# First ten tiles transposed by TensorE instead of the DMA, loads in another order, values kept in accumulator slots

**Profile.** One profiled execution on the slowest core, in us unless ns is written; L12 is line 12 of the kernel. 1 busy time (PEld: TensorE's weight loads), 2 busy tenths in 40 slices (PEclk: granted clock), 3 DMA queues, 4 the chain that ended last, 5 costly groups with the idle time before them and its releaser, 6 DMA issues.

```text
span 2218.8 us, 34600 instructions; the slowest of 8 cores (2198.1 to 2218.8 us)
## 1 busy us (share of the span) xinstructions
PE 2044.6 (92%) x10280; PEld 991.0 (45%) x10386; DVE 1513.8 (68%) x2198; ACT 1140.0 (51%) x1589; POOL 498.5 (22%) x856
## 2 busy tenths in 40 slices
PE   1997999999999999999999656999999999999998
PEld 0443444444444444444444322555555555555553
DVE  3145555487754677636676789789789789788782
ACT  0222233576756588778873775444444444444430
POOL 1000000364413454024450353010101101101111
PEclk9998999999999999999999998999999999999999
DMA  9898999999999799999977320120211111111112
GB/s 198 227 214 232 224 206 276 323 327 317 328 299 312 256 314 313 314 316 323 298 251 237 115 87 34 48 63 21 54 54 39 54 54 39 54 49 39 39 60 74
DMA packets 183843, 392.77 MB, mean 177 GB/s; under 512 B 82566, under 2 KB 91094, under 8 KB 177000
## 3 DMA queue, kind: packets, MB, share of 16 engines
q1 hardware_dynamic: 147736, 278.29, 42.0%
q10 hardware_dynamic: 34048, 91.27, 11.1%
q0 software_dynamic: 1872, 20.97, 6.2%
HBM read 308.03 MB, written 86.02 MB: 178 GB/s over the span
## 4 chain that ended last, share of the span: by engine, by line
PE 65%; DMA 17%; DVE 7%; issue 6%; ACT 3%; POOL 1%; DVEq 0%; SPq 0%; ACTq 0%; POOLq 0%
PE ps L1005 26%; PE ps L1058 18%; PE ps L1020 16%; DMA vr<-v_dram 6%; PE ps L991 4%; DMA v_dram<-gr 3%; DMA wf<-w_prep 3%; DVE cv L647 1%; DMA x1T<-pr 1%; DMA gate_t<-gate_prep 1%; DVE hs L775 1%; DMA x1T<-x_dram 1%; DVE cv L626 1%; DMA gate_t<-gw_dram 1%; ACT gr L834 1%
## 5 line engine op out<-in xcount | busy, mean ns | idle before, releaser
L1005 PE MATMUL ps<-gate_t,x1T 128*128 128x512 bf16 x4513 | 995.9, 380 | 28.1 <-DMA gate_t<-gate_prep 10.3
L1005 PEld LDWEIGHTS ps<-gate_t,x1T 128*128 128x128 bf16 x4608 | 450.7, 98 | 571.1 <-issue 34.2
L1020 PE MATMUL ps<-k3w,m_t 128*128 128x386 bf16 (+1 forms) x2816 | 513.7, 327 | 65.5 <-DVE cv L647 65.0
L1058 PE MATMUL ps<-m_t,hs 128*128 128x512 fp8e4 x2048 | 489.3, 379 | 0.0
L834 ACT ACTIVATE gr<-ps 128x1024 bf16<-128x1024 f32 x288 | 289.3, 1015 | 308.4 <-PE ps L1005 236.2
L861 ACT ACTIVATE cv<-ps,cw_s 128x384 f32<-128x384 f32 (+1 forms) x352 | 200.8, 570 | 435.5 <-PE ps L1020 435.5
L1020 PEld LDWEIGHTS ps<-k3w,m_t 128*128 128x128 fp8e4 x2816 | 272.9, 99 | 295.4 <-issue 108.1
L621 DVE TENSOR_TENSOR pr<-gr,vr 128x1024 bf16<-128x1024 bf16 x256 | 176.0, 688 | 280.8 <-ACT gr L834 232.0
L626 DVE SCALAR_TENSOR_TENSOR cv<-ps,cw_s,cv 128x384 f32<-128x384 f32 (+1 forms) x352 | 210.6, 598 | 147.7 <-ACT cv L861 146.7
L1058 PEld LDWEIGHTS ps<-m_t,hs 128*128 128x128 bf16 x2048 | 200.0, 98 | 205.5
L641 DVE TENSOR_TENSOR acc<-acc,pr 128x1024 f32<-128x1024 f32 x224 | 272.5, 1216 | 0.0
(11 more groups left out here) (101 smaller groups left out, 1417.3 us busy)
## 6 DMA issues: line engine op xcount, KB each, us to landing
vr<-v_dram SPq DMA_DIRECT2D x288, 256.0 KB, 10.5
wf<-w_prep SPq DMA_DIRECT2D x128, 512.0 KB, 12.0
gate_t<-gw_dram SPq DMA_DIRECT2D x27, 2048.0 KB, 12.6
gate_t<-gate_prep POOLq DMA_DIRECT2D x9, 2048.0 KB, 19.9
gw_dram<-gate_t ACTq DMA_DIRECT2D x9, 2048.0 KB, 17.3
xt<-x_tm SPq DMA_DIRECT2D x32, 512.0 KB, 7.7
x_dram<-acc ACTq DMA_DIRECT2D x32, 512.0 KB, 8.6
xt<-x_dram SPq DMA_DIRECT2D x32, 512.0 KB, 3.7
```

What stands on the lines that cost most here:

```text
L1005: mm = E.matmul(ps[:, u + h, :], x1T[:, t % 9, kc, :], gate_t[:, unit % 2, kc, 512 * h:512 * h + 512], start=(kc == 0), stop=(kc == DC - 1))
L1020: mm = E.matmul(ps[:, 4 + f % 3, 0:w], m1_t[:, hc, 128 * kc:128 * kc + 128], k3w[p % 2][:, kc, 0:w], start=(kc == 0), stop=(kc == DC - 1))
L1058: mm = E.matmul(ps[:, u + h, :], hs[p % 3][:, kc, 128 * tt:128 * tt + 128], m2_t[:, kc, 512 * h:512 * h + 512], start=(kc == 0), stop=(kc ...
```

**Timings so far.**

| what | value |
|---|---|
| time, median of 3 | 2221.84 us (2220.11 to 2229.22) |
| profiled execution, its own time | 2220.39 us |
| its span, slowest core | 2218.8 us (cores: 2198.1 to 2218.8) |
| TensorE busy | 2044.6 us, 92% |
| VectorE busy | 1513.8 us, 68% |
| ScalarE busy | 1140.0 us, 51% |
| GpSimd busy | 498.5 us, 22% |
| granted TensorE clock, mean of a core | 0.985 to 0.991 of full speed |
| gate stage on TensorE | 47.7 to 1212 us; the feed-forward network behind it |

**Reference program.**

```python
def attn(x, gate_W, value_W, gamma, beta):        # x: 4 x 8192 x 1024 f32, normalized before
    v = jnp.einsum('bld,ed->ble', x, value_W)
    stacked = jnp.stack([v] + [jnp.roll(v, -s, axis=1) for s in SHIFTS], axis=2)   # 8 shifts and none: 9
    gates = jax.nn.sigmoid(jnp.einsum('bld,ed->ble', x, gate_W)).reshape(B, L, 9, D)
    out = jnp.sum(stacked * gates, axis=2)
    return layernorm(out) * gamma + beta

def ffn(x, w1, conv_w, conv_b, w2):               # 1024 -> 4096 -> 1024, 8-bit rows, ternary weights
    h = bit_linear(x, w1)
    h = silu(depthwise_conv1d(h, conv_w, conv_b))  # three taps along the sequence
    return bit_linear(h, w2)

x = x + _layernorm(attn(_layernorm(x), ...))
x = x + _layernorm(ffn(_layernorm(x), ...))
```

**Modification.** Four things change. (1) The first ten tiles are transposed by TensorE with an identity matrix, eight 128x128 blocks into one PSUM bank, and ScalarE copies them to `x1T`; tiles 0 to 2 come ahead of step 0, each later one two steps ahead of its use. The transposes take turns in the ring of PSUM banks. (2) The loads of the x tiles move from ScalarE's queue to SyncE's, each into its own accumulator slot, those from tile 3 on behind the first half of the value weights; the first gate matrix is issued after the sixth tile's statistics, and the copy of the value weights to DRAM four ticks later. (3) The values of 29 tiles (those whose step lies in their own group) are written into the upper half of their accumulator slot as bf16 instead of `gr`; they are stored to DRAM from there, and the unshifted gate multiplies them in place. So 29 loads of `vr` go, and the slots of `gr` and `vr` are counted by their remaining users. (4) The product that adds up the weight sums over partitions is four steps later and has its own turn in the ring, without a wait for its eviction; the quantization of the weights begins two ticks later.

```diff
+W_STEP = T_TOT + 4
+QUANT_AT = {W_STEP + 5 + 7 * c // 4: c for c in range(NW)}      # was T_TOT + 7 + ...
+TP_BEFORE = {0: [0, 1, 2]}
+for _k in range(3, NSTART):
+    TP_BEFORE[_k - 2] = [_k]
+def bank(p):
+    return 2 * ((p + 2 - NPS) % 4)
+IN_PLACE = [k for g, tiles in enumerate(GROUPS) for k in V_POS[g] if V_ORDER[k] != HALO and V_ORDER[k] in tiles]
+accv, _ = alloc("accv", [128, NACC, 2 * D], BF16, at=acc_off)
 # sync
-            for k in range(NSTART):
-                E.wait_ge(s_x1b, k + 1)
-                ...
-                E.dma_start_transpose(out=x1T[:, x1_slot(k)], in_=pr[:, k % 3, :]).then_inc(s_x1t[x1_slot(k)], 16)
+            E.dma_start(out=identb[:], in_=identb_d).then_inc(s_idb, 16)
+            for k in range(NSTART):
+                if k == 3:
+                    E.wait_ge(s_val[1], 16)
+                for r, lo, hi in v_rows(V_ORDER[k]):
+                    E.dma_start(out=acc[lo:hi, k, :], in_=x_d[r:r + hi - lo, :]).then_inc(s_xld[k], 16)
 # gpsimd
-            E.dma_start(out=gate_t[:, 1], in_=gate_d[0]).then_inc(s_gsw[1], 16)
             for k in range(NSTART):
                 deviation(k)
+                if k == 5:
+                    E.dma_start(out=gate_t[:, 1], in_=gate_d[0]).then_inc(s_gsw[1], 16)
 # vector, in a gate step
+                    if tick in VR_NUM:
+                        m = VR_NUM[tick]
+                        E.wait_ge(s_vld[m % 6], vld_done(m))
+                        value = vr[:, m % 6, :]
+                    else:
+                        k = V_ORDER.index(t)
+                        E.wait_ge(s_vst[k % 10], vst_done(k))
+                        value = accv[:, q % NACC, D:2 * D]
 # scalar
+                for k in TP_BEFORE.get(tick, ()):
+                    E.wait_ge(s_mm, tiles_done(k))
+                    if k == 9:
+                        E.wait_ge(s_hx, 1)
+                    E.activation(x1T[:, x1_slot(k)], ps[:, bank(T_NUM[k]), :].bitcast(BF16).rearrange("p (c t) -> p c t", t=128),
+                                 AF.Copy).then_inc(s_ev, 1)
+                if tick == W_STEP:
+                    E.wait_ge(s_mm, W_NUM + 1)
+                    E.copy(wtot[:], ps[:, bank(W_NUM), 0:2]).then_inc(s_ev, 1)
+                        E.activation(value_rows(s), ps[:, u:u + 2, :], AF.Copy).then_inc(s_ev, 1)
-                    if tick == USTART[u] + 3:
+                    if tick == USTART[u] + (3 if u else 7):
 # tensor
+                for k in TP_BEFORE.get(s, ()):
+                    p = T_NUM[k]
+                    if k == 0:
+                        E.wait_ge(s_idb, 16)
+                    if p >= 4:
+                        E.wait_ge(s_ev, p - 3)
+                    E.wait_ge(s_x1b, k + 1)
+                    tp = ps[:, bank(p), :].bitcast(BF16)
+                    for kc in range(DC):
+                        mm = E.transpose(tp[:, 128 * kc:128 * kc + 128], pr[:, k % 3, 128 * kc:128 * kc + 128], identb[:])
+                    mm.then_inc(s_mm, 1)
+                if s == W_STEP:
+                    E.wait_ge(s_ev, W_NUM - 3)
+                    E.wait_ge(s_const, 16 * 5)
+                    E.wait_ge(s_wsum, 1)
+                    E.matmul(ps[:, bank(W_NUM), 0:2], onesf[:], wsum[:], start=True, stop=True).then_inc(s_mm, 1)
-                if s == T_TOT:
-                    E.wait_ge(s_const, 16 * 6)
-                    E.wait_ge(s_wsum, 1)
-                    E.matmul(ps[:, u, 0:2], onesf[:], wsum[:], start=True, stop=True).then_inc(s_wtp, 1)
-                    E.wait_ge(s_wtc, 1)
```

More of the change, by code:

```diff
@@ L90, with steps_done, tiles_done @@
 T_TOT = max(ABS_AT) + 4
-QUANT_AT = {T_TOT + 7 + 7 * c // 4: c for c in range(NW)}
+W_STEP = T_TOT + 4
+QUANT_AT = {W_STEP + 5 + 7 * c // 4: c for c in range(NW)}
 T_QEND = max(QUANT_AT)
+TP_BEFORE = {0: [0, 1, 2]}
+for _k in range(3, NSTART):
+    TP_BEFORE[_k - 2] = [_k]
+T_NUM = {}
+P_NUM = []
+_p = 0
+for _s in range(NS):
+    for _k in TP_BEFORE.get(_s, ()):
+        T_NUM[_k] = _p
+        _p += 1
+    if _s == W_STEP:
+        W_NUM = _p
+        _p += 1
+    P_NUM.append(_p)
+    _p += 1
+NPS = _p
+def steps_done(s):
+    return P_NUM[s - 1] + 1
+def tiles_done(k):
+    return T_NUM[k] + 1
+def bank(p):
+    return 2 * ((p + 2 - NPS) % 4)
+IN_PLACE = [k for g, tiles in enumerate(GROUPS) for k in V_POS[g] if V_ORDER[k] != HALO and V_ORDER[k] in tiles]
+GR_USER = [s for s in range(NS) if STEPS[s][0] == "g" or STEPS[s][1] not in IN_PLACE]
+GR_NUM = {s: m for m, s in enumerate(GR_USER)}
+IN_PLACE_TILES = [V_ORDER[k] for k in IN_PLACE]
+VR_USER = [s for s in G_NUM if STEPS[s][2] or STEPS[s][4] not in IN_PLACE_TILES]
+VR_NUM = {s: m for m, s in enumerate(VR_USER)}
 F0 = NS
@@ L223, in semaphores @@
         return [semaphore(f"{n}{i}") for i in range(k)]
-    s_const, s_kpad, s_m2l, s_xv, s_x1s, s_gmb = (semaphore(n) for n in ("const", "kpad", "m2l", "xv", "x1s", "gmb"))
+    s_const, s_idb, s_kpad, s_m2l, s_xv, s_x1s, s_gmb = (semaphore(n) for n in ("const", "idb", "kpad", "m2l", "xv", "x1s", "gmb"))
     s_hmv, s_hsu = (semaphore(n) for n in ("hmv", "hsu"))
-    s_val, s_xld, s_x1t, s_vst = semaphores("val", 4), semaphores("xld", 6), semaphores("x1t", 9), semaphores("vst", 3)
+    s_val, s_xld, s_x1t, s_vst = semaphores("val", 4), semaphores("xld", NSTART), semaphores("x1t", 9), semaphores("vst", 10)
     s_vld, s_gld, s_gst, s_gsw = semaphores("vld", 6), semaphores("gld", 2), semaphores("gst", 2), semaphores("gsw", 2)
@@ L232, in build_program @@
     s_out = semaphores("outst", 2)
-    s_mm, s_wtp, s_w1, s_mtr, s_sbc, s_wmm = (semaphore(n) for n in ("mm", "wtp", "w1", "mtr", "sbc", "wmm"))
-    s_ev, s_sqa, s_sqb, s_sqr, s_x3, s_rnd, s_wab, s_wtc, s_wrnd, s_tap, s_silu, s_yev = (
-        semaphore(n) for n in ("ev", "sqa", "sqb", "sqr", "x3", "rnd", "wab", "wtc", "wrnd", "tap", "silu", "yev"))
+    s_mm, s_w1, s_mtr, s_sbc, s_wmm = (semaphore(n) for n in ("mm", "w1", "mtr", "sbc", "wmm"))
+    s_ev, s_sqa, s_sqb, s_sqr, s_x3, s_rnd, s_wab, s_wrnd, s_tap, s_silu, s_yev = (
+        semaphore(n) for n in ("ev", "sqa", "sqb", "sqr", "x3", "rnd", "wab", "wrnd", "tap", "silu", "yev"))
     s_x1b, s_mvv, s_hx, s_bn, s_prod, s_add, s_d1, s_d2, s_p3, s_mx, s_k3 = (
@@ L264, in x1t_done, with vld_done @@
     def x1t_done(k):
-        return 16 * len([r for r in range(k + 1) if x1_slot(r) == x1_slot(k)])
-    def vld_done(n):
-        return 16 * sum(2 if STEPS[G_NUM[r]][4] == HALO else 1 for r in range(n % 6, n + 1, 6))
+        return 16 * len([r for r in range(NSTART, k + 1) if x1_slot(r) == x1_slot(k)])
+    def vld_done(m):
+        return 16 * sum(2 if STEPS[VR_USER[r]][4] == HALO else 1 for r in range(m % 6, m + 1, 6))
     def w_chunk(c):
@@ L282, in vst_done @@
     def vst_done(k):
[L284 to L287, removed]
+        return 16 * (k // 10 + 1) + (16 if k % 10 == 0 else 0)
     def v_needed(t, j):
@@ L303, in _ @@
         def _(E):
+            E.dma_start(out=identb[:], in_=identb_d).then_inc(s_idb, 16)
             for k in range(NSTART):
-                E.wait_ge(s_x1b, k + 1)
-                if k == 9:
-                    E.wait_ge(s_mm, 1)
-                    E.wait_ge(s_hx, 1)
-                E.dma_start_transpose(out=x1T[:, x1_slot(k)], in_=pr[:, k % 3, :]).then_inc(s_x1t[x1_slot(k)], 16)
-            for o, i in ((identf[:], identf_d), (identb[:], identb_d), (onesf[:], onesf_d), (convw[:], convw_d),
+                if k == 3:
+                    E.wait_ge(s_val[1], 16)
+                for r, lo, hi in v_rows(V_ORDER[k]):
+                    E.dma_start(out=acc[lo:hi, k, :], in_=x_d[r:r + hi - lo, :]).then_inc(s_xld[k], 16)
+            for o, i in ((identf[:], identf_d), (onesf[:], onesf_d), (convw[:], convw_d),
                          (convb[:], convb_d), (mask[:], mask_d)):
@@ L316, in load_v @@
             def load_v(s):
[L317 to L324, removed]
+                if s in VR_NUM:
+                    _, _, j, _, t, _, _ = STEPS[s]
+                    m = VR_NUM[s]
+                    if m >= 6:
+                        E.wait_ge(s_prod, STEPS[VR_USER[m - 6]][6] + 1)
+                    for k in range(stored[0] + 1, v_needed(t, j) + 1):
+                        E.wait_ge(s_vst[k % 10], vst_done(k))
                         stored[0] = k
@@ L328, in load_v @@
                             row = 63 + SHIFTS[j] + (CT + 1) * r
-                            E.dma_start(out=vr[r:r + 97:32, n % 6, 0:HN],
-                                        in_=v_d[row:row + 1, :].rearrange("o (g c) -> (o g) c", c=HN)).then_inc(s_vld[n % 6], 16)
+                            E.dma_start(out=vr[r:r + 97:32, m % 6, 0:HN],
+                                        in_=v_d[row:row + 1, :].rearrange("o (g c) -> (o g) c", c=HN)).then_inc(s_vld[m % 6], 16)
                     else:
-                        E.dma_start(out=vr[:, n % 6, :], in_=token_rows(v_d, t, SHIFTS[j])).then_inc(s_vld[n % 6], 16)
```

(103 more changed lines are left out.)

4 lines of the change are left out of this document (removed).

**After the run.** New time over old: 0.9841, so faster.

The kernel after takes 2189.3 us in the median (2221.84 before); the ratio is 0.9841, with a 95% interval of 0.9816 to 0.9866. Times, ratios and profiles in this document leave out executions in which the cores of one die ran at a lower granted clock than the others. The prediction said 2185 us, 2168 to 2204.

What follows compares the result with a forecast made beforehand. The prediction took TensorE, busy 92% of the span, to bound the kernel. Opening 23, weight sums 6 and first-group waits 8 summed to 37 us saved from 2221.84; it named 2185 us, range 2168 to 2204.

Steps and rivals of the forecast that it cites:

- the opening: Start of the gate stage, before TensorE's first gate unit: 29 us sooner less 6 us of transposes, so 23 us gained.
- the weight sums: Gate stage, product adding up the weight sums: placing it later takes away TensorE's wait of 6.0 us.
- two waits of the first group: First group of the gate stage: waits of 10.3 and 5.6 us after slow value loads and a late gate load; half counted, 8 us.
- the end of step 0 at 22 us, where it was 51: Opening: 3.6 MB takes about 18 us at 198 GB/s, normalizing, transposes and eviction partly behind it; 29 us sooner.
- The transposes between the steps: Opening, between value steps: seven tiles' transposes at 0.9 us a tile, 0.11 us a block, cost 6 us.
- The feared other side: Gate stage: DMA 91 to 99% busy up to 300 us, gates come no earlier, seven transposes added; about 2228 us.

**Why the prediction was right, and where its terms were off.**

The main cause of the gain of 1.6% (2221.84 to 2189.3 us) is the opening: TensorE's first gate unit starts 15.6 us sooner in the mean of the cores. The second cause is the later product of the weight sums, 9.1 us. The remaining 8.4 us lie in the first two groups of the gate stage, and their cause is open.

The prediction added up 37 us, 23 for the opening, 6 for the weight sums and 8 for two waits of the first group, and named 2185 us. The mechanism of its two large terms was right, their sizes were not. That the sum came within 5 us is in part luck: the opening was 7 us too high, the weight sums 3 too low, and the 8 us for the two waits happen to lie near the 8.4 whose cause is open.

- **What bounds the kernel.** The prediction said that each idle microsecond of TensorE in the gate stage moves all behind it. That held: from the fourth group of tiles to the end 1279.2 us pass after and 1279.6 before, so the 33.1 us gained by then reached the end.
- **Why the first transposing transfer was late.** The prediction said only that it was held up. It was issued at 15.03 us and landed at 47.47, 0.3 us behind an x tile; the first gate matrix had landed at 42.9 (issued at 4.72, 38.2 us to landing). With only that gate load put later in the kernel before, the first transposing transfer took 18.60 us instead of 32.44, again landing 0.3 us behind an x tile and 6.0 behind the last weights. So what it stood behind is the loads under way, and the gate matrix made these longer. Another transposing transfer, issued at 38.45 beside the late gate load, took 19.97, and the first gate unit came 6.0 us sooner, not 15.6. With the rest of the change, but the gate load early as before, it came 7.2 us sooner. Only both parts together give the 15.6. Whether the transposes had to leave the DMA for it, or a still later gate load and the new order of the x tiles would have done, was not tried.
- **The opening was sized at 23 us and gave 16.2 on the slowest core; this is the mis-sized term.** The step that failed is "the end of step 0 at 22 us, where it was 51". It ended at about 33.9, and before at 53.3 (when ScalarE could begin on it), so step 0 came about 19 us sooner and not 29. The estimate took 3.6 MB at 198 GB/s, 18 us, and put little behind it. Already the last value weights landed at 25.2 (issued at 3.40, 21.8 us to landing), as x tiles that step 0 doesn't need were loaded beside them. And tile 2, the last that step 0 needs, had its statistics only at 20.8 us, and its normalization then stood in VectorE's order behind the statistics of tile 3, whose load waits for half of the value weights and came in at 25.7. With tile 2 normalized first, step 0 started 3.1 us sooner, at 25.1. The rest is a plain chain (normalization 0.80 us, transposes 1.01) and step 0 itself, 5.26 us for 16 products instead of 3.45 as later.
- **The transposes between the steps were sized at 6 us and cost 3.1** (7 x 0.45, from steps 3.90 us apart with a tile's transposes between and 3.45 without). The two errors partly cancel: 47.72 - 28.68 = 19.0 us sooner, where 29 was forecast, less 2.9 for the longer row of value steps, where 6 was forecast, is 16.2. The page TensorE: Matmul & The Clock Gate of the Trainium skill (Part 4: PE-mode transpose) gives 390 ns for a 128x128 transpose in isolation and 275 ns in one kernel. No run here times a single one; eight in a row took 0.61 us, 76 ns each, and for a row the measurement decides.
- **The weight sums were sized at 6 us and gave 9.1.** The mechanism was right, the size left out what follows the wait: the product and its eviction (6.9 us of pause in all) and 2.2 us at a granted clock of 0.88 in the 18.7 us behind it. With the product back at its old step, without the wait for its eviction, 8.1 of the 9.1 us returned.
- **The two waits of the first group were counted at 8 us and gave 4.3 on the slowest core**: the gate matrix's 7.0 instead of 10.3, the halo tile's 4.6 instead of 5.6. The whole group became 4.6 us shorter there, 3.2 in the mean. The reason given, that eight loads and ten transposing transfers leave that stretch, fails for the transfers: they had landed by 64.5 us, and the waits ended at 177.3 and 219.4. The cause of the waits still stands: in the chain of waits the value loads of this group take 27.8 and 27.2 us (28.3 and 26.8 before), and GpSimd, held up by them, issues a gate matrix late.
- **The values in place.** The prediction gave the values kept in accumulator slots, with their 29 loads fewer, a share of these waits. With all values through `gr` and `vr` again the kernel has nearly the same mean span in the profile (2178.2 against 2177.6 us) and 2.3 us more over all executions; its ratio to the kernel before, 0.9888 (0.9851 to 0.9925) against 0.9841 (0.9816 to 0.9866), leaves room for a gain of some us. Whether the values in place gain anything is open.
- **The feared other side is there in part.** The prediction named a way to be wrong: an earlier start was to be lost in waits for gate matrices, as the DMA is nearly always busy. The 15.6 us were not lost. But the 3 us more that came with tile 2 normalized first were gone again: the first gate unit started at 64.6 instead of 67.6, the second group at 339.4 in both.
- **What stays open.** The first two groups, from the first gate unit on, take 562.0 us before and 552.0 to 558.4 in the five kernels with TensorE's transposes. That spread of 6 us among kernels that differ little there is nearly the size of the 8.4 us between before and after, so these are not put down to one part of the change. With the gate load alone put later in the kernel before, the two groups took 557.9 us, so nearly half of the 8.4 came without the transposes by TensorE and without values in place.

**What to carry to other kernels.**

A transposing transfer in the opening can come as late as the large loads that are under way beside it, here on all cores just behind an x tile: keep the transposes off the DMA and the loads that are needed later out of the way; here either alone gave less than half of both. A time that is worked out from bytes is only when the data may be there: follow the last tile that the first step needs through each engine's program order, since one wait for a later tile in between holds up the tile that is ready. A wait of TensorE costs more than its length where the clock falls behind it: here a wait of 6.0 us cost 9.1, and moving the product a few steps later, with its own turn in the buffers, removed both.

**What the runs showed of the hardware.**

A transposing transfer can take many times its usual time beside large loads: on the slowest core of the kernel before, the median of the ten took 4.5 us from issue to landing and the first 32.4 us. With the gate load later the median was 10.0 us and the first took 18.6. On all eight cores of both kernels the first landed 0.2 to 0.4 us behind an x tile; the transfer beside the late gate load landed 1.9 us behind that load on the slowest core (58.4 and 56.5). The traces show the coincidence; what in the DMA makes them wait was not tried.

Eight transposes in a row took 1.01 us on TensorE ahead of step 0 and 0.61 us between the steps.
